# Attention values as one block of four column groups for a tile, with reciprocal, down products and fillers reordered

**Profiler page.** One profiled execution on the slowest core, in us unless ns is written; L12 is line 12 of the kernel. 1 busy time (PEld: TensorE's weight loads), 2 busy tenths in 40 slices (PEclk: granted clock), 3 DMA queues, 4 the chain that ended last, 5 costly groups with the idle time before them and its releaser, 6 DMA issues.

```text
span 44.2 us, 1017 instructions; the slowest of 8 cores (43.2 to 44.2 us)
## 1 busy us (share of the span) xinstructions
PE 38.9 (88%) x334; PEld 27.7 (63%) x334; DVE 30.0 (68%) x87; ACT 27.3 (62%) x66; POOL 28.7 (65%) x50
## 2 busy tenths in 40 slices
PE   1999999999999999979589999999999969799900
PEld 1242943479679573839358594489979668589700
DVE  0002996896989899987895699998993954481320
ACT  2900991773399479889998369879289332909000
POOL 4961997989944998899677999999994003100000
PEclk9999999999999999999999999999999999999999
DMA  0498989999997810000000000000000000000021
GB/s 0 30 313 85 130 199 278 274 304 301 316 319 254 356 59 0 0 0 22 0 0 0 0 7 0 0 7 15 0 0 0 0 0 0 0 0 0 0 63 56
DMA packets 1883, 3.74 MB, mean 85 GB/s; under 512 B 211, under 2 KB 982, under 8 KB 1878
## 3 DMA queue, kind: packets, MB, share of 16 engines
q1 hardware_dynamic: 1878, 3.69, 29.6%
HBM read 3.55 MB, written 0.13 MB: 83 GB/s over the span
## 4 chain that ended last, share of the span: by engine, by line
PE 58%; DVE 26%; issue 5%; POOL 3%; POOLq 1%; DVEq 0%
PE psum L921 10%; PE psum L928 9%; PE psum L943 9%; PE psum L1031 5%; PE psum L1111 5%; DVE rden L806 4%; PE psum L1163 4%; DVE amax L734 3%; DVE bst L668 3%; PE psum L1046 3%; POOL rstd L307 3%; PE psum L1152 2%; PE psum L1058 2%; PE psum L936 2%; DVE gq L757 2%
## 5 line engine op out<-in xcount | busy, mean ns | idle before, releaser
L307 POOL TENSOR_TENSOR rstd<-veps,neg_half 128x1 f32<-128x1 f32 x8 | 4.4, 554 | 4.9 <-DVE veps L678 4.6
L921 PE MATMUL psum<-warm 128*128 128x512 bf16 x14 | 5.8, 559 | 1.0 <-DVE warm L627 1.0
L943 PEld LDWEIGHTS psum<-pr,dg 128*128 128x128 f32 x32 | 4.0, 191 | 1.1 <-issue 1.0
L484 ACT ACT_TABLE_LOAD x3 | 3.8, 1283 | 0.8 <-PEq L1330 0.8
L928 PE MATMUL psum<-kv,prefix 128*128 128x512 f32 x8 | 4.2, 652 | 0.0
L943 PE MATMUL psum<-pr,dg 128*128 128x128 f32 x32 | 4.1, 278 | 0.0
L569 ACT ACTIVATE gt<-psum,b_up 128x128 f32<-128x128 f32 x8 | 2.3, 369 | 1.8 <-PE psum L1152 1.8
L921 PEld LDWEIGHTS psum<-warm 128*128 128x128 bf16 x14 | 1.6, 130 | 2.8 <-issue 1.7
L657 DVE TENSOR_TENSOR pr<-psum,q 128x512 f32<-128x512 f32 x4 | 2.8, 691 | 0.6 <-PE psum L928 0.6
L326 POOL TENSOR_TENSOR gup<-tree_pack_s,gup 128x32 f32<-128x32 f32 (+4 forms) x5 | 2.9, 570 | 0.4
L790 DVE TENSOR_REDUCE nmax<-psum 128x8 f32<-128x512 f32 x4 | 2.7, 682 | 0.3 <-PE psum L1031 0.3
(11 more groups left out here) (136 smaller groups left out, 104.4 us busy)
## 6 DMA issues: line engine op xcount, KB each, us to landing
tree_pack_s<-all_dram SPq DMA_DIRECT2D x1, 1016.0 KB, 8.8
w_pack_s<-all_dram SPq DMA_DIRECT2D x2, 256.0 KB, 5.9
diag_pack_s<-all_dram SPq DMA_DIRECT2D x1, 512.0 KB, 9.7
up_pack_s<-all_dram SPq DMA_DIRECT2D x1, 268.0 KB, 9.0
dn_pack_s<-all_dram SPq DMA_DIRECT2D x1, 260.0 KB, 6.7
k_pack_s<-all_dram SPq DMA_DIRECT2D x1, 256.0 KB, 3.3
ctx_pack_s<-all_dram SPq DMA_DIRECT2D x1, 196.0 KB, 6.7
attn_pack_s<-all_dram SPq DMA_DIRECT2D x1, 193.0 KB, 7.1
```

Of the source, the lines that this page charges most:

```text
L307: nc.gpsimd.tensor_tensor(rstd[:, n, one], veps[:, n, one], neg_half[:, one], ALU.pow).then_inc(rstd_ok[n], 1)
L484: nc.scalar.activation(scratch[:, 1:2], scratch[:, 0:1], function)
L921: nc.tensor.matmul(bank[b], warm[:].broadcast_to([P, P]), warm[:].broadcast_to([P, 512]), start=True, stop=True)
L943: last = nc.tensor.matmul(retained[t][:, 0:D], dg[:, t], pr0[:, t, d], start=False, stop=(d == HD - 1))
```

**Timings so far.**

| what | before |
|---|---|
| time, median of 3 (lowest, highest) | 46.02 us (45.88, 48.41) |
| time of the profiled execution | 45.89 us |
| its span, slowest of 8 cores | 44.2 us |
| TensorE busy | 38.9 us, 88% |
| VectorE, ScalarE, GpSimd busy | 30.0, 27.3, 28.7 us |
| share of the chain that ended last | PE 58%, DVE 26%, issue 5%, POOL 3% |
| keep-warm pair before the first prefix product, in the chain | 0.85 us from 5.55 |
| copy of `pt` of tile 1, unit 0, on VectorE | 0.68 us from 31.96 |
| granted TensorE clock | 1.000 on the slowest core |

**Reference program.**

```python
x = x + retention(layernorm(x), ctx, ctx)                  # no projections
x = x + ternary_ffn(layernorm(x), w1, w2)                  # weights in -1, 0, 1; activations in 8 bits
x = x + attention(layernorm(x), ctx, ctx, Wq, Wk, Wv, Wo)  # 16 heads of 8, softmax over 64 keys
x = x + butterfly_ffn(layernorm(x), W_exp, up, down, W_con)
# attention:
attn = softmax(q @ k.T / sqrt(8))
ctx  = (attn @ v) ; return ctx @ Wo.T + bo
# butterfly_ffn:
h = gelu(butterfly(x @ W_exp + b_exp, up) + up_bias)
return butterfly(h, down) @ W_con + b_con + down_bias
# x: (32, 64, 128) f32, hidden size 512
```

**Change tried.**

- `values(t)` takes both units of a tile in one call and runs the four column groups in turn; the sums of both units come before the values of both. The waits of VectorE follow (`t + 1` signals in place of `2t + 2`). `residual_o(0)` and `residual_o(1)` stand ahead of `values(0)`.
- On VectorE the inverse and the division of tile 1 come before `normalise3(0)`; the copy of `pt` of tile 1, unit 1, is VectorE's and that of unit 0 ScalarE's, the other way round than before.
- `mix_down_near` and `down_low` stand earlier in TensorE's list, the copy of `w_dn` goes to ScalarE, and `down_mlp(0)` is split in two halves around `up_mlp(1)`.
- `spread_k(2)` and `spread_k(3)` come before the load of the Exp table, `place_v(1)` before `evacuate_xn(1)`, and `dequantise_g` moves on VectorE. The keep-warm products ahead of the first `states` are three of 256 columns in place of two of 512.

```diff
@@ -554,6 +554,11 @@
                 act.wait_ge(m_tr, 1)
                 nc.scalar.activation(xm_t[:, 0], xm_turned[0][:, 0:P], ACT.Copy).then_inc(m_xt[0], 1)
 
+            def evacuate_wdn():
+
+                act.wait_ge(f_dn, 1)
+                nc.scalar.activation(w_dn[:], dn_low.rearrange("p (c o) -> p c o", c=NC), ACT.Copy).then_inc(f_wdn, 1)
+
             def evacuate_wup():
 
                 act.wait_ge(f_upt, 1)
@@ -594,18 +599,18 @@
             round_g0(0)
             round_g0(1)
             quantise_g1()
-
-            load_table(ACT.Exp)
             spread_k(2)
             spread_k(3)
+
+            load_table(ACT.Exp)
             evacuate_xn(0)
             copy_bias()
             evacuate_up(0)
             evacuate_q(0)
             evacuate_up(1)
             place_v(0)
+            place_v(1)
             evacuate_xn(1)
-            place_v(1)
             evacuate_q(1)
             softmax_exp(0, 0)
             evacuate_dnrows()
@@ -614,11 +619,12 @@
             evacuate_pt(0, 1)
             softmax_exp(1, 0)
             softmax_exp(1, 1)
-            evacuate_pt(1, 1)
+            evacuate_pt(1, 0)
 
             load_table(ACT.Gelu)
             evacuate_wup()
             evacuate_xm0()
+            evacuate_wdn()
             gelu_up(0)
             gelu_up(1)
 
@@ -802,12 +808,12 @@
 
             def invert_weights(t):
 
-                dve.wait_ge(a_den, 2 * t + 2)
+                dve.wait_ge(a_den, t + 1)
                 nc.vector.reciprocal(rden[:, t], num_den[t][0]).then_inc(a_rd, 1)
 
             def divide_values(t):
 
-                dve.wait_ge(a_pv, 2 * t + 2)
+                dve.wait_ge(a_pv, t + 1)
                 dve.wait_ge(a_rd, t + 1)
                 nc.vector.tensor_tensor(ont[:, t], num_den[t][1], rden[:, t], ALU.mult).then_inc(a_ot, 1)
 
@@ -815,11 +821,6 @@
 
                 dve.wait_ge(m_tr, 2)
                 nc.vector.tensor_copy(xm_t[:, 1], xm_turned[1][:, 0:P]).then_inc(m_xt[1], 1)
-
-            def evacuate_wdn():
-
-                dve.wait_ge(f_dn, 1)
-                nc.vector.tensor_copy(w_dn[:], dn_low.rearrange("p (c o) -> p c o", c=NC)).then_inc(f_wdn, 1)
 
             def keep_x2(t):
 
@@ -872,14 +873,14 @@
             step_g(0)
             quantise_g0(0)
             quantise_g0(1)
+            dequantise_g(0)
             measure_g(1)
             step_g(1)
-            dequantise_g(0)
-            dequantise_g(1)
             add_ternary(0)
             raw_statistics(2, 0)
             statistics(2, 0)
             guard_variance(2, 0)
+            dequantise_g(1)
             round_g1()
             normalise2(0)
             add_ternary(1)
@@ -895,30 +896,29 @@
             subtract_max(1, 1)
             invert_weights(0)
             divide_values(0)
-            evacuate_pt(1, 0)
+            evacuate_pt(1, 1)
             raw_statistics(3, 0)
             statistics(3, 0)
             guard_variance(3, 0)
-            normalise3(0)
             invert_weights(1)
             divide_values(1)
+            normalise3(0)
             keep_x3(0)
             raw_statistics(3, 1)
             statistics(3, 1)
             guard_variance(3, 1)
             normalise3(1)
             evacuate_xm1()
-            evacuate_wdn()
             keep_x3(1)
             add_out(0)
             add_out(1)
 
         @block.tensor
         def _(pe):
-            def keep_warm(b, n):
+            def keep_warm(b, n, columns=512):
 
                 for _ in range(n):
-                    nc.tensor.matmul(bank[b], warm[:].broadcast_to([P, P]), warm[:].broadcast_to([P, 512]),
+                    nc.tensor.matmul(bank[b][:, 0:columns], warm[:].broadcast_to([P, P]), warm[:].broadcast_to([P, columns]),
                                      start=True, stop=True)
 
             def states(t, j):
@@ -1046,24 +1046,24 @@
                     last = nc.tensor.transpose(p_turned[u][:, c * P:(c + 1) * P], pe_[:, t, u, c * P:(c + 1) * P], ident[:])
                 last.then_inc(a_ptr, 1)
 
-            def values(t, u):
-
-                pe.wait_ge(a_pt[2 * t + u], 2)
+            def values(t):
+
+                pe.wait_ge(a_pt[2 * t], 2)
+                pe.wait_ge(a_pt[2 * t + 1], 2)
+                pe.wait_ge((x2_copied, a_sh)[t], (2, 4)[t])
                 pe.wait_ge(a_vz, 2)
-                pe.wait_ge((x2_copied, a_sh)[t], (2, 4)[t])
                 pe.wait_ge(oz_ok, 1)
+                groups = [(2 * u + g, u, g) for u in range(2) for g in range(2)]
                 for w in range(2):
-                    for g in range(2):
-                        j = 2 * u + g
+                    for j, u, g in groups:
                         last = nc.tensor.matmul(num_den[t][0][j * R:(j + 1) * R], oz[:, w], pt[:, t, u, 2 * g + w],
                                                 start=(w == 0), stop=(w == 1))
                 last.then_inc(a_den, 1)
                 for c in range(2):
                     half = slice(c * S, (c + 1) * S)
                     for w in range(2):
-                        for g in range(2):
+                        for j, u, g in groups:
                             i = 2 * g + w
-                            j = 2 * u + g
                             last = nc.tensor.matmul(num_den[t][1][j * R:(j + 1) * R, half], vz[:, 2 * t + c, NC * u + i],
                                                     pt[:, t, u, i, half], start=(w == 0), stop=(w == 1))
                 last.then_inc(a_pv, 1)
@@ -1169,7 +1169,7 @@
             residual_x(0)
             residual_x(1)
             pe.wait_ge(r_k[0], 1)
-            keep_warm(6, 2)
+            keep_warm(6, 3, 256)
             states(0, 0)
             states(0, 1)
             states(1, 0)
@@ -1196,39 +1196,38 @@
             transpose_gq(1, 0)
             transpose_gq(1, 1)
             up_low(1)
+            mix_down_near(0)
             ternary_out(1)
             transpose_xn(0)
-            mix_down_near(0)
+            mix_down_near(1)
             project_q(0)
-            mix_down_near(1)
+            mix_down_near(2)
             scores(0, 0)
             scores(0, 1)
             transpose_xn(1)
-            mix_down_near(2)
+            mix_down_near(3)
             project_q(1)
-            mix_down_near(3)
             scores(1, 0)
             transpose_p(0, 0)
             scores(1, 1)
             transpose_p(0, 1)
-            values(0, 0)
-            values(0, 1)
+            residual_o(0)
+            residual_o(1)
+            values(0)
             transpose_p(1, 0)
             transpose_p(1, 1)
-            residual_o(0)
             project_o(0)
-            values(1, 0)
-            values(1, 1)
+            values(1)
             transpose_up()
-            residual_o(1)
+            down_low(0)
             project_o(1)
             transpose_xm(0)
-            down_low(0)
+            down_low(1)
             up_mlp(0)
             transpose_xm(1)
-            down_low(1)
+            down_mlp(0, (0, 1))
             up_mlp(1)
-            down_mlp(0, range(NC))
+            down_mlp(0, (2, 3))
             down_mlp(1, range(NC))
 
 
```

**Predicted.** The prediction took the end from tile 1's path through a TensorE and VectorE relay; 0.2 + 0.15 + 0.4, about 0.8 us with rounding, took 45.95 to 45.15, forecast as 45.2 us, range 44.5 to 45.9.

**Outcome.** Faster: a run takes 2.7% less time than it did.

| | before | after |
|---|---|---|
| time, median | 45.95 us (45.84 to 48.41) | 44.66 us (44.63 to 46.50) |
| ratio | | 0.9726, interval 0.9690 to 0.9761 |
| profiled execution, time and slowest core's span | 45.89, 44.2 us | 44.69, 42.7 us |
| TensorE, VectorE, ScalarE, GpSimd busy | 38.9, 30.0, 27.3, 28.7 us | 37.6, 29.3, 27.9, 28.9 us |

The kernel is 2.7% faster, 1.29 us. The highest times of both come from disturbed runs, which the ratio leaves out.

A forecast was written before the change was run, and what follows sets the result against it.

The forecast's parts named there:

- the length of the block: Value products of a tile: four column groups in turn take 1.4 to 1.5 us, against 1.78 before with two.
- why it is short: Value products: four column groups alternate instead of two; wide products gain, short ones are near their weight loads' pace.
- the middle is worth nothing: Table load and near products: moving them reorders ScalarE work without shortening it, gaining about nothing.
- the start: Warm products at the start: three of 256 columns for two of 512 give up to 0.2 us.
- The tail: Last down products: 1.35 us left behind the last up products instead of 1.80; gain 0.45, less perhaps 0.05.
- The moved normalisation: VectorE after tile 1's division: normalisation and x3 copy delay tile 1's statistics and give back 0.1 us.
- The other side: Value block: four groups run no faster than two, and the delayed normalisation eats the tail's gain, for 46.1 us.

**Why the forecast had the direction and the range, and too small a gain.**

The kernel went from 45.95 to 44.66 us, 2.7% less. The forecast was 45.2 us in a range of 44.5 to 45.9, and it held a change within 2% likelier than one beyond. The time came out near the lower end of the range. The direction and the tail's path were right; three of the four terms of the sum were mis-sized, two too small and one too large, and the errors cancelled in part.

Every trace splits at the same points. The table has the stretches between start times on the slowest core, and the time of the kernel, all in us:

| kernel | ternary statistics of tile 1 to first scores | first scores to reciprocal of tile 1 | last up products to last addition | time |
|---|---|---|---|---|
| before | 9.77 | 10.14 | 2.98 | 45.95 |
| changed | 9.47 | 9.54 | 2.54 | 44.66 |
| before, with the four-group block alone | 9.77 | 10.22 | 2.98 | 46.19 |
| changed, normalisation back ahead of the reciprocal | 9.46 | 10.40 | 2.54 | 45.54 |
| changed, all of unit 0 before all of unit 1 in the block | 9.45 | 10.89 | 2.54 | 46.01 |
| changed, table load and near products back | 9.81 | 9.53 | 2.53 | 44.91 |
| changed, whole tail back | 9.46 | 9.54 | 2.98 | 44.69 |
| changed, down products of tile 0 in one piece | 9.46 | 9.53 | 2.98 | 44.86 |

The stretch between the second and the third column is 4.53 to 4.55 us in all of them.

**The main cause.** The largest gain, 0.60 us, lies between the first scores and the reciprocal of tile 1, and it needs two things at once: a short block of value products and a reciprocal that is free to start. The traces have 0.3 more in the middle and 0.44 in the tail. Before, TensorE made the sums and values of one unit and then those of the other. With that order put back inside the changed kernel's block, and nothing else, the kernel took 46.01 us against 44.64 for the changed kernel beside it. The block took 1.77 us in place of 1.09. Tile 0's block so delayed tile 1's block by 0.68, and inside that one the reciprocal began 1.37 in place of 0.70 after its start. The 1.37 us lost are more than the block can have gained: this form also waits for both units' copies, and so lacks the early start that unit 0 had before the change (at 29.20, before the second copy was done at 29.97). Against the first scores, tile 1's block starts 0.38 later in the changed kernel (8.84 against 8.46), and its reciprocal follows 0.98 sooner.

**The block pays only with the VectorE order.** With the block alone put into the kernel before, the time was 46.19 us, ratio 1.0027 (0.9990 to 1.0063): the products were short, but the reciprocal stood behind a normalisation that waited for 1/std, and began at 34.15. With the changed kernel's normalisation put back ahead of the reciprocal, 45.54 us, 0.88 above the changed kernel. The order alone was not run. An estimate: with the kernel before's order inside the block the reciprocal can start 1.37 after the block, which is 34.07 for the block start at 32.70, against its 34.38; so the order alone gains 0.3 at most. The other changes on this stretch (the exchange of the two copies between VectorE and ScalarE, the earlier residual products) were not tested alone. The Trainium skill says in "TensorE: Matmul & The Clock Gate", section "Architectural detail: the array is 16× 32×32, not 1× 128×128", that VectorE's queue is strictly first in, first out. The trace agrees: with the normalisation back, sums finished near 33.2, and the reciprocal began at 34.10 behind the normalisation that began at 33.77.

**Step that failed: the length of the block.** The forecast took 1.4 to 1.5 us for it, since the short products were near the pace of their weight loads. It measured 1.09 to 1.10. The weight loads were no floor: before, 16 loads of the short products lay in 0.56 us, after, 32 of them in 0.60. The block that counts is tile 0's, because tile 1's transposes stand behind it; of tile 1's block only the sums at its head are ahead of the reciprocal, and there the forecast's 0.65 us from block start to reciprocal was close to the 0.70 measured. To compare with the forecast's times, 0.43 that came in from earlier stages is added to those of the changed kernel: the transposes start at 31.09 where it had 31.4, tile 1's values at 33.08 where it had 33.4, the reciprocal at 33.78 where it had 34.05. So 0.60 was gained where it had 0.3. Its working was also loose: 29.97 and the terms 1.45, 1.09 and 0.7 make 33.2 and not 33.4, and its 0.3 less 0.1 enters the sum as 0.15, which comes to 0.75 in all.

**Step that failed: why it is short.** The forecast spoke of four groups in turn. With the products taken in pairs of groups inside each stage, still all sums before all values, the kernel took 44.69 us and the block was as short, 1.12. What counts here is that the other unit's products stand near in the list: 8 records away they overlapped, behind 24 they did not. In the changed kernel 16 sum records start in 0.43 us, and with all of unit 0 first only 8 do. Four records are at work in the first 0.05 us of the changed block, and of the one in pairs too, against two with all of unit 0 first. In the one in pairs the first eight records of the list are of two groups only, so TensorE took products of the other two from further down. The Trainium skill, "TensorEngine Tiling (Array Packing)", section "Key Properties", says that different tiles of the array can load weights and multiply in parallel; the counts agree with it. How far ahead TensorE takes such products was not measured.

**Step that failed: the middle is worth nothing.** The forecast looked at ScalarE, where reordering shortens little, and overlooked TensorE. The first near product (a filler that helps to build `w_dn`) waited for a key spread that stood behind the table load, and held up the query projection behind it; in the kernel before the projection began 0.62 after the copy of its input began. With the table load and the near products put back the kernel took 44.91 us, 0.27 above the changed kernel, and the projection began 0.77 after that copy, in place of 0.31. The stretch to the first scores grew by 0.34, to what it was in the kernel before. The interval of this run reaches the changed kernel's time, so the size rests on the trace.

**Step that failed: the start.** The shorter warm products were to give 0.2. The slowest cores' traces show 0.13, but cores of one trace differ by more. As a mean of the eight cores, the ternary statistics of tile 1 come at 14.00 us before and 13.85 with the block alone, both with the long warm products, and at 13.82 and 13.92 in two traces of the changed kernel. No gain can be told from that; it was not tested alone.

**The tail: right in the trace, open in the time.** The forecast had 0.4, and the traces show 0.44. But with the whole tail undone the kernel took 44.69 us, no more than the changed kernel, and with only the down products in one piece 44.86 us, 0.22 more, while the mean span of the cores rose by 0.37 and 0.42 us. Three other comparisons say about 0.4. Middle and values make 0.90 of the 1.29 gained. The kernel with all of unit 0 first is 0.32 shorter than before in the first column and 0.75 longer in the second, yet took the same time, which asks for 0.4 from the third. With the normalisation put back the first two columns save 0.05, and the time was about 0.4 less than before. So the tail's worth in device time is not settled: 0.03 and 0.22 by undoing it, about 0.4 by these sums. What hides it in the two runs lies outside the spans.

**The moved normalisation** did not delay tile 1: from reciprocal to last up products it is 4.54 us before and after, where 0.1 was taken off.

**The other side**, that four groups run no faster than two, did not come about. Its price, 46.1 us, is near the 46.01 of the block that does not overlap, but by other terms: it put tile 1's reciprocal 0.12 later than before and let the normalisation eat the tail's gain, where against the first scores the reciprocal came 0.75 later and middle and tail paid for it. That the numbers agree is luck.

**What to carry to other kernels.**

Products of different column groups overlapped here only when they stood near each other in TensorE's list (8 records apart, not 24). So put all products of one stage for all groups together, first the stage that the other engine needs first, and judge it by when that engine's operand is complete. Then look at what stands ahead of the consumer in its own in-order list: here the shorter block alone gained nothing, and 0.88 us hung on moving one normalisation that waited for a third engine. A filler product in TensorE's list is free only if its own operand is there; one that waited here held up the chain behind it for 0.3 us. What undoing a part costs is not what the part gave: the two runs that undid the block's order and the VectorE order cost 1.37 and 0.88 us, on a stretch that gained 0.60.

**What was not expected of the hardware.**

- Sums of two units written one unit after the other, 8 records each, start within 0.44 us (32.65 to 33.09), as when the four column groups alternate; with 16 value records between them the reciprocal that waits for the second unit's sums starts 1.37 us after the block instead of 0.70.
- 32-column weight loads followed each other faster than the earlier rows suggested: 32 in 0.60 us, against 16 in 0.56.
- A span of the cores that is 0.37 to 0.42 us longer on the mean gave 0.03 and 0.22 us of device time when the tail was lengthened, but 0.80 us of span gave 0.88 us of time when the lengthening came at the reciprocal (mean spans 43.07 and 42.27 us).
